# An eight-core diffusion transformer block: Silu, memsets, one weight cast and ten filler products moved or cut in the opening of the program

## The chip, the cores and the metric

The kernel runs on the 8 cores of one Trainium2 chip, each core on one batch element. All cores run the same program and read the same weights from HBM; nothing is exchanged between them. The metric is the device time in microseconds (us) of the slowest core, the median of several executions.

Engine names as the profile has them: PE is TensorE (matmuls; PEld its weight loads), DVE is VectorE, ACT is ScalarE, POOL is GpSimd, SP is the engine whose queue issues the DMA transfers.

## The reference

Four transformer layers (0 to 3), each with self attention, cross attention to a context of 77 tokens, and a feed-forward part. A core's `x` is 256 tokens by 256 features, in two tiles of 128 tokens ("tok 0" and "tok 1"). Each part begins with a layer norm, whose gain and shift come from the condition vector:

```python
g = (c @ gw + gb)[:, None, :]            # layer 0; layer 1 is alike
bt = (c @ bw + bb)[:, None, :]
attn_in = _ln(x, lw, lb) * (1.0 + g) + bt
...
mod = jax.nn.silu(c) @ W_ada + b_ada      # layers 2 and 3
h1 = _modulate(_ln(x), sh_msa, sc_msa)
qkv = h1 @ W_qkv + b_qkv
```

In layer 0 queries and keys are also rotated (rope). Silu of the condition vector is thus needed by layers 2 and 3 alone, whose condition products come far down the program (POOL's `multiply_mod` waits for it there).

## The kernel before

**Precision.** A float32 matrix product is made of three float16 products: every operand is split into a high part (the cast to float16) and a low part (the rest). For weights ACT makes the high part (`high_weights`, line 927) and POOL the low part (`low_weights`, line 1535); two chunks, `DVE_CHUNKS = range(1, 3)`, have their low part made by DVE (line 1416).

**Weights.** They stream in chunks of 128 x 1024 float32 (512 KB) through 5 slots of `staging`. `CHUNKS` gives the order: chunk 0 is the condition matrix of the first norm ("mod 0"), chunks 1 to 8 are the weights of layer 0's self attention, then mod 1 and so on. I call the weight chunks w0, w1, w2 ... from here: w0 holds queries of heads 0 to 7, w1 their keys, w2 values, w3 queries of heads 8 to 15, w4 their keys. SP issues the transfer of a chunk once its slot's last chunk has been read by both ACT and POOL (or DVE). In the four text tables, `c25` means the cast or the low part of entry 25 of `CHUNKS`, which is the first chunk of layer 1's self attention.

**Order.** Nothing is scheduled at run time: each engine works through a list in order (`PE_TEXT`, `ACT_TEXT`, `DVE_TEXT`, `POOL_TEXT`) after a short opening written out in code, and waits at semaphores. Whoever waits holds up all that stands behind it on its engine. A `Z` entry in `PE_TEXT` is filler: `Z616` is 16 products of zeros into bank 6 (128 x 512, result unused), which keep PE busy; the opening has `IDLE_FIRST = 8` more just ahead of it.

**The opening.** DVE takes the statistics of `x` and normalises it (`xn`); PE transposes `xn` (line 668) and then does its 8 + 16 filler products (line 660). DVE multiplies mod 0 by the condition (line 1454), sums it (line 1387) and forms gain and shift (lines 1395 to 1408). Then comes the first norm step: `hidden_of` on DVE (line 1193), `high_hidden` on ACT (lines 946, 950, 952; once for tok 0 and once for tok 1), `low_hidden` on DVE (line 1152). ACT casts `EARLY_CHUNKS = 2` weight chunks (w0, w1) ahead of that step and w2 to w4 behind it. POOL makes rstd (line 1557), clears `zeros`, makes the low part of w0, sets the constant columns of `values` and clears `keys_c`, and then makes the low parts of w3 and w4. PE's first real group, `qa000` (queries 0, tok 0), needs the hidden state of tok 0 and w0.

**The rotation.** `by_tables` on DVE (line 1237) multiplies a group of queries or keys by the cosine and sine tables. The cosine results lie in four buffers, so the fifth group has to wait until the first one is done with (queries: by POOL's `low_turned_queries`, `Xa00` in `POOL_TEXT`, line 1566):

```python
if r >= TERMS:
    wait_turned(dve, ROTATIONS[r - TERMS])
```

`POOL_TEXT` begins `c6 c7 Xa00 c8 Xa10 m0.1 c10 ...`; the fifth group in DVE's order is `ka10`.

**Silu.** ACT makes exp(-c) near the start (line 1086). DVE's three steps (lines 1424, 1426, 1428: add 1, reciprocal, multiply by c) stand at the entry `silu` of `DVE_TEXT`, in the middle of layer 0's self attention:

```
Nb00 Ta01 Da20 Ta60 Ta11 Ma31 Ma21 Ma51 Ta70 Ma41 Da01 Ra20 Da30 silu Ta51 Ta41 Ra30 Ra01 Ta21 Da21 Ma71 Ta31 Ma61
```

Here T is the low part of turned probabilities, R of heads, M a row maximum, D the division of heads. PE is at `Z713 Wa212` (13 filler products, then heads times values) at that time. POOL's list near it is `c17 m1.0 c18 c19 c20 Pb00 c21`, where m1.0 is the product of the first condition chunk of layer 1 and Pb00 the rstd of the next norm; ACT's is `Aa00 c25 Hb00`, with the next norm step behind the cast of c25.

Of the kernel before, what the change touches and what calls it, by code (L numbers as in the profile page):

```python
# [40 lines left out]
PROBS, TURNED = 4, 4  # L41
IDLE_FIRST = 8
FIRST_CHUNKS = 5
EARLY_CHUNKS = 2
DVE_CHUNKS = range(1, 3)


# [50 lines left out]


PE_TEXT = """  # L100
Z616 qa000 ka001 ka012 xa003 ya004 qa105 ka100 ya011 xa102 ka113 qa015 Sa0042 ya101 ya110 qa113 va012 va115 xa113
Sa2002 va001 xa013 Ta004 Ta100 Ta202 Ta303 va104 Sa4002 Wa003 Wa101 Ra003 Ta400 Sa0142 Ra101 Ta505 Oa00 Sa6030 Oa10
Ta011 Nb004 Ta112 Wa205 Ta603 Sa2140 Ta701 Sa4153 Ra202 Z703 Wa010 Ta214 Wa301 Ta313 Oa20 Ta410 Ta512 Ra015 Ra301
Z713 Wa212 Sa6101 Oa01 Ra215 Oa30 Wa114 Ta612 Ta713 Ra111 Kb100 Kb004 Wa315 Hb0021 Vb103 zb004 Oa11 Ra310 zb105 Oa21
# [81 lines left out]
def name_of(op, st, i=0, tok=0):  # L186
    return f"{op}{LETTERS[st.index]}{i:x}{tok}"
# [82 lines left out]
WEIGHT_CHUNKS = [c for c in CHUNKS if c[0] == "w"]  # L270
# [50 lines left out]
def build(nc, A, out, vec_at):  # L321
    with ExitStack() as ctx:
# [211 lines left out]
        def out_view(st, tok):  # L534
            return bank(out_name(st, tok))[:, 0:D]
# [26 lines left out]
        def slot_of(c):  # L562
            return CHUNKS.index(c) % SLOTS

        def chunk_arrived(c):
            return 16 * (CHUNKS.index(c) // SLOTS + 1)
# [10 lines left out]
        def staged(c):  # L577
            return staging[:, slot_of(c), 0:chunk_columns(c)]
# [345 lines left out]
        def _(act):  # L924
            def high_weights(c):
                act.wait_ge(chunk_in[slot_of(c)], chunk_arrived(c))
                nc.scalar.copy(chunk_out(c, HI), staged(c)).then_inc(weights_high, 1)  # L927
# [11 lines left out]
            def high_hidden(st, tok):  # L939

                name = name_of("H", st, 0, tok)
                cut = tok_cut(tok)
                act.wait_ge(mod_ready, mods_needed(st))
                act.wait_ge(product_made, made(name, 1))
                g = bank(name, 1)[:, 0:P]
                nc.scalar.activation(g, g, ACT.Identity, bias=shift[:, st.layer, norm_of(st), 1:2],
                                     scale=gain[:, st.layer, norm_of(st), 1:2]).then_inc(affine_act, 1)

                act.wait_ge(affine_dve, AFFINE[name])
                nc.scalar.copy(hidden[:, HI, 0, cut], bank(name, 0)[:, 0:P]).then_inc(hidden_high, 1)  # L950
                act.wait_ge(affine_act, HIDDEN_HIGH[name])
                nc.scalar.copy(hidden[:, HI, 1, cut], g).then_inc(hidden_high, 1)
# [133 lines left out]
            nc.scalar.activation(cond[:, 1], cond[:, 0], ACT.Exp, scale=-1.0).then_inc(silu_exp, 1)  # L1086
            for c in WEIGHT_CHUNKS[0:EARLY_CHUNKS]:
                high_weights(c)
            for tok in range(TT):
                high_hidden(STAGES[0], tok)  # L1090
            for c in WEIGHT_CHUNKS[EARLY_CHUNKS:FIRST_CHUNKS]:
                high_weights(c)
# [52 lines left out]
        def _(dve):  # L1145
# [21 lines left out]
            def normalise(st, tok):  # L1167
                dve.wait_ge(rstd_made, POWERS[name_of("P", st, 0, tok)])
                source = out_view(STAGES[st.index - 1], tok) if st.index else x[:, tok]
                nc.vector.tensor_scalar(xn[:, tok], source.rearrange("p (d c) -> p d c", d=DT), mv[:, tok, 0:1],  # L1170
                                        rstd[:, tok:tok + 1], ALU.subtract, ALU.mult).then_inc(xn_made, 1)
# [249 lines left out]
            def silu():  # L1421

                dve.wait_ge(silu_exp, 1)
                nc.vector.tensor_scalar(cond[:, 1], cond[:, 1], 1.0, None, ALU.add).then_inc(silu_step, 1)
                dve.wait_ge(silu_step, 1)
                nc.vector.reciprocal(cond[:, 1], cond[:, 1]).then_inc(silu_step, 1)
                dve.wait_ge(silu_step, 2)
                nc.vector.tensor_tensor(cond[:, 1], cond[:, 1], cond[:, 0], ALU.mult).then_inc(silu_step, 1)
# [20 lines left out]
                add_eps(STAGES[0], tok, tok + 1)  # L1449
            for tok in range(TT):  # L1450
                normalise(STAGES[0], tok)
            dve.wait_ge(cond_in, 16)
            dve.wait_ge(chunk_in[slot_of(first)], chunk_arrived(first))
            nc.vector.tensor_tensor(staged(first).rearrange("p (j k) -> p j k", j=4),
# [10 lines left out]

            for name in DVE_ORDER:
                if name == "silu":
                    silu()
                    make_masks()
                    continue  # L1470
                if name == "x1":
# [59 lines left out]
        def _(pool):  # L1531
            def low_weights(c):
                n = WEIGHT_CHUNKS.index(c) + 1
                pool.wait_ge(weights_high, n)
                nc.gpsimd.tensor_tensor(chunk_out(c, LO), staged(c), chunk_out(c, HI), ALU.subtract)\  # L1535
                    .then_inc(weights_low, 1)
                pool.wait_ge(weights_low, low_counts(n)[1])
                pool.sem_inc(slot_free[slot_of(c)], 1)
# [32 lines left out]
            for tok in range(TT):  # L1571
                powers(STAGES[0], tok, tok + 1)
            nc.gpsimd.memset(zeros[:], 0.0).then_inc(zeros_set, 1)
            low_weights(WEIGHT_CHUNKS[0])
            for big, one in ((True, 64), (False, 16)):
                nc.gpsimd.memset(values[big][:, HI, :, :, one:one + 2], 1.0)
                nc.gpsimd.memset(values[big][:, LO, :, :, one:one + 2], 0.0)
# [1 line left out]
                nc.gpsimd.memset(values_c[big][:, LO, :, one:one + 2], 0.0)  # L1579

            nc.gpsimd.memset(keys_c[:], 0.0).then_inc(buffers_set, 1)
            for n in range(1, FIRST_CHUNKS):
                if n not in DVE_CHUNKS:
                    low_weights(WEIGHT_CHUNKS[n])
# [142 lines left out]
```

## Time and profile before

| | us |
|---|---|
| median of 3 runs | 424.83 (424.82 to 424.99) |
| the profiled execution, its own time | 424.94 |
| its span on core 0, the slowest | 423.1 |
| spans of cores 1 to 7 | 417.8, 419.3, 415.8, 416.7, 419.5, 416.3, 418.1 |

| engine, core 0 | busy us | share |
|---|---|---|
| PE | 355.7 | 84% |
| DVE | 320.3 | 76% |
| ACT | 293.6 | 69% |
| POOL | 171.1 | 40% |

The span runs from the first to the last instruction on a core; the execution's own time is 1.84 us longer. All rows below are of core 0 unless a group says otherwise. Times in rows are us from the start of the span.

### The profile page before, as it was taken

To read this page: it belongs to the slowest core of one execution; us is meant where nothing else is said; L and a number is where in the kernel's file an instruction comes from. 1 tells how busy PE (TensorE), PEld (TensorE's weight loads), DVE (VectorE), ACT (ScalarE), POOL (GpSimd) and SP (SyncE) were. 2 spreads that over 40 slices of the span, in tenths; PEclk is the share of its full clock that TensorE was granted. 3 is DMA by queue.
4 is the path that set the end of the run, shared out by engine and by line. 5 is a ranking of instruction groups with operands and counts; after the bars stand their busy time and mean duration, and the time that the engine had idled before them with its cause. 6 is when DMAs were issued, how large, how long until landed. Compare 5 with 4: busy or idle time off the path is not lost.

```text
span 423.1 us, 11345 instructions; the slowest of 8 cores (415.8 to 423.1 us)
## 1 busy us (share of the span) xinstructions
PE 355.7 (84%) x4260; PEld 262.5 (62%) x4260; DVE 320.3 (76%) x758; ACT 293.6 (69%) x729; POOL 171.1 (40%) x116
## 2 busy tenths in 40 slices
PE   0999788979889898888997977988878978887787
PEld 0585456756668686667875955456655654655556
DVE  2689999978974668999786557799765558987852
ACT  1667789356897998884765575488695767956853
POOL 1699746864388599752000066200060440000010
PEclk9999999999999999999999898699898999999999
DMA  6982651711567556461000025400030000000000
GB/s 151 298 258 85 216 185 50 194 58 51 164 200 225 162 161 191 150 225 52 4 2 0 3 69 182 149 3 0 4 100 3 0 2 2 2 2 2 1 3 25
DMA packets 11780, 38.40 MB, mean 91 GB/s; under 512 B 1303, under 2 KB 2768, under 8 KB 11728
## 3 DMA queue, kind: packets, MB, share of 16 engines
q1 hardware_dynamic: 11728, 37.69, 28.9%
q8 instruction: 35, 0.57, 0.5%
q14 instruction: 17, 0.14, 0.1%
HBM read 37.42 MB, written 0.26 MB: 89 GB/s over the span
## 4 chain that ended last, share of the span: by engine, by line
PE 36%; DVE 31%; POOL 10%; ACT 10%; issue 8%; DMA 2%; SPq 0%; DVEq 0%; POOLq 0%; ACTq 0%
PE bank L582 8%; PE bank L584 7%; PE bank L583 7%; DVE turned L1152 7%; DVE neg_max L1344 6%; POOL ff_w L1535 5%; PE bank L660 4%; PE bank L813 3%; ACT probs L1059 3%; PE bank L782 2%; DVE heads L1367 2%; POOL self_w L1535 2%; POOL cross_w L1535 2%; DMA ident<-in_ident 2%; DVE mod_raw L1387 2%
## 5 line engine op out<-in xcount | busy, mean ns | idle before, releaser
L1059 ACT ACTIVATE probs<-bank,neg_max 128x256 f32<-128x256 f32 (+1 forms) x256 | 82.9, 409 | 24.9 <-DVE neg_max L1344 21.9
L1557 POOL TENSOR_TENSOR rstd<-var_eps,minus_half 128x1 f32<-128x1 f32 x24 | 13.1, 548 | 151.0 <-DVE var_eps L1164 149.4
L1152 DVE TENSOR_TENSOR turned<-bank,turned 128x512 f16<-128x512 f32 (+1 forms) x96 | 63.4, 681 | 9.2 <-ACT turned L1070 8.5
L813 PE MATMUL bank<-ident,probs 128*128 128x128 f32 (+1 forms) x384 | 56.8, 279 | 6.4 <-ACT probs L1059 3.8
L1070 ACT CAST turned<-bank 128x512 f16<-128x512 f32 (+1 forms) x96 | 54.3, 600 | 10.7 <-PE bank L813 10.3
L1344 DVE TENSOR_REDUCE neg_max<-bank 128x2 f32<-128x512 f32 (+1 forms) x96 | 56.5, 612 | 4.3 <-PE bank L782 2.3
L1535 POOL TENSOR_TENSOR self_w<-staging,self_w 128x1024 f16<-128x1024 f32 x18 | 38.9, 2163 | 33.7 <-ACT self_w L927 32.8
L813 PEld LDWEIGHTS bank<-ident,probs 128*128 128x128 f32 (+1 forms) x384 | 42.1, 143 | 16.7 <-ACT probs L1059 8.9
L1535 POOL TENSOR_TENSOR cross_w<-staging,cross_w 128x1024 f16<-128x1024 f32 (+1 forms) x21 | 43.8, 2084 | 15.6 <-ACT cross_w L927 14.5
L1535 POOL TENSOR_TENSOR ff_w<-staging,ff_w 128x1024 f16<-128x1024 f32 x18 | 38.5, 2142 | 23.1 <-ACT ff_w L927 21.5
L660 PE MATMUL bank<-zeros 128*128 128x512 f16 x166 | 47.4, 422 | 0.0
L1152 DVE TENSOR_TENSOR tall<-bank,tall 128x256 f16<-128x256 f32 (+1 forms) x50 | 24.8, 503 | 14.3 <-ACT tall L1048 6.2
L582 PE MATMUL bank<-hidden,self_w 128*128 128x128 f16 x160 | 28.7, 224 | 2.0 <-DVE hidden L1152 2.0
L927 ACT CAST self_w<-staging 128x1024 f16<-128x1024 f32 x20 | 20.8, 1050 | 13.5 <-DMA staging<-in_w 8.4
L582 PEld LDWEIGHTS bank<-values,turned 128*128 128x128 f16 x256 | 21.7, 96 | 12.6 <-issue 8.8
L582 PE MATMUL bank<-values,turned 128*128 128x65 f16 (+1 forms) x256 | 24.3, 182 | 6.2 <-DVE turned L1152 5.5
L582 PE MATMUL bank<-hidden,ff_w 128*128 128x128 f16 x160 | 29.5, 227 | 0.0
L583 PE MATMUL bank<-hidden,ff_w 128*128 128x128 f16 x160 | 29.4, 227 | 0.0
L584 PE MATMUL bank<-hidden,ff_w 128*128 128x128 f16 x160 | 29.3, 227 | 0.0
L584 PE MATMUL bank<-hidden,self_w 128*128 128x128 f16 x160 | 28.7, 224 | 0.0
L583 PE MATMUL bank<-hidden,self_w 128*128 128x128 f16 x160 | 28.7, 224 | 0.0
L660 PEld LDWEIGHTS bank<-zeros 128*128 128x128 f16 x166 | 17.0, 106 | 16.7 <-issue 7.5
(203 smaller groups left out, 1121.4 us busy)
## 6 DMA issues: line engine op xcount, KB each, us to landing
staging<-in_w SPq DMA_DIRECT2D x58, 512.0 KB, 4.8
staging<-in_mod_w SPq DMA_DIRECT2D x11, 512.0 KB, 4.6
x<-in_x SPq DMA_DIRECT2D x1, 256.0 KB, 2.8
staging<-in_w SPq DMA_DIRECT2D x1, 256.0 KB, 3.0
out_dram<-x SPq DMA_DIRECT2D x2, 128.0 KB, 1.7
cond<-in_cond SPq DMA_DIRECT2D x1, 128.0 KB, 5.4
cos_t<-in_cos_t SPq DMA_DIRECT2D x1, 128.0 KB, 6.8
sin_t<-in_sin_t SPq DMA_DIRECT2D x1, 128.0 KB, 7.0
```

The costliest lines, as they stand in the source:

```text
L582: nc.tensor.matmul(o, left[HI], right[HI], start=start, stop=False)
L583: nc.tensor.matmul(o, left[HI], right[LO], start=False, stop=False)
L584: return nc.tensor.matmul(o, left[LO], right[HI], start=False, stop=stop)
L660: nc.tensor.matmul(banks[b][:], zeros[:, 0:P], zeros[:], start=True, stop=True)
L813: last = nc.tensor.transpose(bank(name)[0:n, i * P:(i + 1) * P], probs[:, ring, i * n:(i + 1) * n], ident[:])
L927: nc.scalar.copy(chunk_out(c, HI), staged(c)).then_inc(weights_high, 1)
L1059: last = nc.scalar.activation(probs[:, n % PROBS, r * w:(r + 1) * w], bank(name, k)[:, r * w:(r + 1) * w], ACT.Exp, bias=neg_max[:, n % 4, ...
L1070: nc.scalar.copy(turned[0:n, UNITS[name] % TURNED, HI], bank(name)[0:n]).then_inc(turned_high, 1)
L1152: return nc.vector.tensor_tensor(o, src, high, ALU.subtract)
L1344: nc.vector.tensor_reduce(neg_max[:, n % 4, 0:st.per], s, AXX, ALU.max, negate=True).then_inc(max_made, 1)
L1535: nc.gpsimd.tensor_tensor(chunk_out(c, LO), staged(c), chunk_out(c, HI), ALU.subtract)\
L1557: nc.gpsimd.tensor_tensor(rstd[:, tok:tok + 1], var_eps[:, tok:tok + 1], minus_half[:, 0:1], ALU.pow).then_inc(rstd_made, 1)
```

## The change

Four edits, all in the opening, one of them taking work out of the middle:

1. DVE's three Silu steps move from the entry `silu` to the place right after `xn`, ahead of the product with mod 0. (The entry stays in the table and now makes the masks only.)
2. POOL's memsets of `values`, `values_c` and `keys_c` move ahead of the low part of w0.
3. `EARLY_CHUNKS` is 1 for 2: ACT casts only w0 ahead of the first norm step, and w1 after it.
4. `Z606` for `Z616`: with the 8 of the opening 14 filler products for 24.

```diff
-EARLY_CHUNKS = 2
+EARLY_CHUNKS = 1
...
-Z616 qa000 ka001 ka012 xa003 ya004 qa105 ka100 ...
+Z606 qa000 ka001 ka012 xa003 ya004 qa105 ka100 ...
...
                 normalise(STAGES[0], tok)
+            silu()
             dve.wait_ge(cond_in, 16)
...
                 if name == "silu":
-                    silu()
                     make_masks()
...
             nc.gpsimd.memset(zeros[:], 0.0).then_inc(zeros_set, 1)
-            low_weights(WEIGHT_CHUNKS[0])
             for big, one in ((True, 64), (False, 16)):
...
             nc.gpsimd.memset(keys_c[:], 0.0).then_inc(buffers_set, 1)
+            low_weights(WEIGHT_CHUNKS[0])
             for n in range(1, FIRST_CHUNKS):
```

On ACT at the start of the program (`self_w` is the region that the weights of self attention are cast into, `hidden` the normed state), before:

```order
L1086 ACTIVATE cond<-cond 128x256
L927 CAST self_w<-staging 128x1024 x2
L946 ACTIVATE bank<-bank,shift,gain 128x128
L950 CAST hidden<-bank 128x128
L952 CAST hidden<-bank 128x128
```

and now:

```order
L1086 ACTIVATE cond<-cond 128x256
L927 CAST self_w<-staging 128x1024
L946 ACTIVATE bank<-bank,shift,gain 128x128
L950 CAST hidden<-bank 128x128
L952 CAST hidden<-bank 128x128
```

The cast of w1 has gone behind both norm steps; four casts stand there for three.

On DVE at the start of the program (`cond` holds the condition vector, `staging` mod 0), now:

```order
L1170 TENSOR_SCALAR xn<-x,mv,rstd 128x256 x2
L1424 TENSOR_SCALAR cond<-cond 128x256
L1426 RECIPROCAL cond<-cond 128x256
L1428 TENSOR_TENSOR cond<-cond 128x256
L1455 TENSOR_TENSOR staging<-staging,cond 128x1024
L1387 TENSOR_REDUCE mod_raw<-staging 128x4
```

and the place in layer 0's self attention where these three rows stood before, between the division of heads and the low parts of turned probabilities:

```order
L1367 TENSOR_TENSOR heads<-bank,recips 128x256
L1424 TENSOR_SCALAR cond<-cond 128x256
L1426 RECIPROCAL cond<-cond 128x256
L1428 TENSOR_TENSOR cond<-cond 128x256
L1206 TENSOR_REDUCE pair_mask<-vec 128x1 x2
L1152 TENSOR_TENSOR turned<-bank,turned 128x512 x2
```

The three Silu rows are now ahead of the product with mod 0 and no longer ahead of the low parts.

## Rows read from the trace of the kernel before

**Rows 1.** Timeline of PE's fillers: start, us, engine, line, operation, tiles, count

```profile
11.31 7.85 PE L660 MATMUL bank<-zeros 128*128 128x512 f16 x24
```

**Rows 2.** Timeline of POOL, DVE and ACT in the opening; brackets: idle before, releaser

```profile
14.07 2.12 POOL L1535 TENSOR_TENSOR self_w<-staging,self_w 128x1024 f16<-128x1024 f32 x1 [7.79 <-ACT self_w L927]
16.93 2.18 POOL L1581 MEMSET keys_c<- 128x2496 f16 x1
19.44 2.73 POOL L1535 TENSOR_TENSOR self_w<-staging,self_w 128x1024 f16<-128x1024 f32 x1 [0.33 <-ACT self_w L927]
...
5.85 0.58 DVE L1170 TENSOR_SCALAR xn<-x,mv,rstd 128x256 f32<-128x256 f32 x1
10.20 1.23 DVE L1454 TENSOR_TENSOR staging<-staging,cond 128x1024 f32<-128x1024 f32 x1 [3.77 <-DMA staging<-in_mod_w]
13.12 0.16 DVE L1395 TENSOR_TENSOR mod_sum<-mod_raw,vec 128x4 f32<-128x4 f32 x1 [0.44 <-DMA vec<-in_vectors]
17.59 2.59 DVE L1416 TENSOR_TENSOR self_w<-staging,self_w 128x1024 f16<-128x1024 f32 x2
...
6.67 0.42 ACT L1086 ACTIVATE cond<-cond 128x256 f32<-128x256 f32 x1 [4.65 <-DMA cond<-in_cond]
12.95 1.04 ACT L927 CAST self_w<-staging 128x1024 f16<-128x1024 f32 x1 [5.86 <-DMA staging<-in_w]
15.84 0.42 ACT L946 ACTIVATE bank<-bank,shift,gain 128x128 f32<-128x128 f32 x1
17.17 2.19 ACT L927 CAST self_w<-staging 128x1024 f16<-128x1024 f32 x2
```

**Rows 3.** DMA issue of w3, at 10.76 us: count, size, us to landing

```profile
staging<-in_w SPq DMA_DIRECT2D x1, 512.0 KB, 7.5
```

**Rows 4.** Timeline, Xa00 on POOL and the start of ka10 on DVE

```profile
29.89 1.16 POOL L1566 TENSOR_TENSOR queries<-ff_w,queries 128x512 f16<-128x512 f32 x1 [0.18 <-ACT keys L971]
31.14 0.69 DVE L1237 SCALAR_TENSOR_TENSOR ff_w<-bank,cos_t 128x512 f32<-128x512 f32 x1 [0.41 <-PE bank L584]
```

**Rows 5.** The same two places on core 4

```profile
29.27 1.16 POOL L1566 TENSOR_TENSOR queries<-ff_w,queries 128x512 f16<-128x512 f32 x1 [0.18 <-POOL self_w L1535]
30.52 0.69 DVE L1237 SCALAR_TENSOR_TENSOR ff_w<-bank,cos_t 128x512 f32<-128x512 f32 x1 [1.68 <-PE bank L584]
```

**Rows 6.** Timeline of DVE and PE around Silu

```profile
67.60 0.28 DVE L1424 TENSOR_SCALAR cond<-cond 128x256 f32<-128x256 f32 x1
67.92 1.75 DVE L1426 RECIPROCAL cond<-cond 128x256 f32<-128x256 f32 x1
69.70 2.01 DVE L1428 TENSOR_TENSOR cond<-cond 128x256 f32<-128x256 f32 x1
...
69.27 2.97 PE L660 MATMUL bank<-zeros 128*128 128x512 f16 x13
73.26 0.19 PE L582 MATMUL bank<-values,turned 128*128 128x65 f16 x1 [1.01 <-DVE turned L1152]
```

**Rows 7.** Timeline of POOL in the same stretch: m1.0, c18, Pb00

```profile
69.09 2.35 POOL L1545 TENSOR_TENSOR staging<-staging,cond 128x1024 f32<-128x1024 f32 x1 [3.62 <-DMA staging<-in_mod_w]
71.39 2.31 POOL L1535 TENSOR_TENSOR ff_w<-staging,ff_w 128x1024 f16<-128x1024 f32 x1
...
78.84 0.55 POOL L1557 TENSOR_TENSOR rstd<-var_eps,minus_half 128x1 f32<-128x1 f32 x1 [0.18 <-POOL ff_w L1535]
```

**Rows 8.** Timeline of ACT at c25, and the DMA issue of c25 at 78.73 us

```profile
85.77 1.04 ACT L927 CAST self_w<-staging 128x1024 f16<-128x1024 f32 x1 [4.94 <-PE bank L857]
...
staging<-in_w SPq DMA_DIRECT2D x1, 512.0 KB, 6.9
```

**Rows 9.** The DMA issue of c25 on core 2, at 78.75 us

```profile
staging<-in_w SPq DMA_DIRECT2D x1, 512.0 KB, 3.7
```

**Rows 10.** Windows: busy time of five engines, granted clock, DMA share, GB/s; core 0

```profile
295.00:300.00 5.00, 4.79 (x73) 3.51 (x75) 2.91 (x11) 1.43 (x5) 0.00 (x0) 0.66 0.01 3
```

**Rows 11.** The same window on core 5

```profile
295.00:300.00 5.00, 4.55 (x51) 2.85 (x48) 3.91 (x12) 3.42 (x14) 0.55 (x1) 1.00 0.00 0
```

More of the change, by code:

```diff
@@ L100 @@
 PE_TEXT = """
-Z616 qa000 ka001 ka012 xa003 ya004 qa105 ka100 ya011 xa102 ka113 qa015 Sa0042 ya101 ya110 qa113 va012 va115 xa113
+Z606 qa000 ka001 ka012 xa003 ya004 qa105 ka100 ya011 xa102 ka113 qa015 Sa0042 ya101 ya110 qa113 va012 va115 xa113
 Sa2002 va001 xa013 Ta004 Ta100 Ta202 Ta303 va104 Sa4002 Wa003 Wa101 Ra003 Ta400 Sa0142 Ra101 Ta505 Oa00 Sa6030 Oa10
```

## Prediction, made before the changed kernel ran

> **What bounds the kernel now.** I read the spans of all cores first: core 0 decides with 423.1 us, 3.6 more than the next core (419.5). Then the chain of work that ended last on core 0. Its opening is the load of the identity, PE's transposes, the 24 filler products, and PE at work without a gap up to 39.6 us; so PE looks like the bound of the opening, and the fillers like its price. Then I read the timeline of each engine there, and this is what the reader is to see: being on the chain does not mean that a shorter chain ends earlier. The engine that runs second may be right behind.
>
> PE's fillers end near 19.0 us [rows 1], and the first real product starts then. What it needs was there sooner: the low part of w0 at 16.19 us [rows 2]. So PE wastes some 2 us. But DVE's `ka10` starts at 31.14 us, after idling, and POOL's `Xa00` ends at 31.05 [rows 4]. The code makes `ka10`, the fifth rotation, wait for exactly that (four cosine buffers). The profile names a PE product as the releaser; core 4 settles it: there POOL ends at 30.43, DVE starts at 30.52, and DVE had idled for 1.68 us [rows 5]. Five of the eight cores show the same 0.09 us between the two. From 31.14 us DVE works without a pause for over 10 us. The opening is therefore paid by POOL's queue, and POOL's queue in turn (w3, w4, a bias, c6, c7, Xa00) runs back to back from the low part of w3, which starts at 19.44 [rows 2]. That one waits for ACT's cast of w3, and the cast waits for the transfer: issued at 10.76 us, landed 7.5 later, at 18.26 [rows 3].
>
> **Ten filler products and the order on ACT.** A filler of 512 columns takes 0.427 us at 1.2 GHz and 0.213 at 2.4: the 7.85 us of the 24 [rows 1] are 12 of the one and 12 of the other, so the clock rose at about 16.4 us. Nothing in the change lies ahead of that on PE, so 14 fillers end at 11.31 + 12 x 0.427 + 2 x 0.213 = 16.86 us, and PE is 2.13 us earlier. It finds its inputs: ACT casts w0 until 13.99, goes to the norm steps at once (they took from 15.84 to 17.17, 1.33 us, for both tokens [rows 2]) and ends them at 15.3 to 16.2 instead of 17.17. Casts of w1 and w2 follow (1.04 us each), to 17.3 or 18.2. Then w3, which lands at 18.26 as before. So nothing here moves POOL's start on w3, whether PE gains 2.1 us or not.
>
> What does move is its length. The low part of w3 took 2.73 us where that of w0 took 2.12 [rows 2]: DVE was still making the low part of w2 until 20.18, both reading SBUF. Now DVE makes w1 and w2 from 16.4 us on, 2.59 us for both [rows 2], 16.8 if the norm steps are later, and is done by 19.0 to 19.4. The 0.6 us is saved. `Xa00` ends at 30.45, `ka10` starts at 30.5: **the opening gives 0.60 us**, not 2.1. The other 1.5 us of PE's lead become waits: PE reaches the first scores at about 30.0 and needs `Xa00`.
>
> **The memsets.** They took from 16.35 to 19.11 on POOL [rows 2] while POOL had 0.33 us to wait anyway. Now they run from 6.3 to about 9.1, in the 7.79 us that POOL idled ahead of w0. They cost nothing, and by themselves bring nothing, because w3's cast ends at 19.36.
>
> **Silu at the start.** exp(-c) is ready at 7.09 us. Then 0.28 + 1.75 + about 0.28 us (the third step's 2.01 at its old place has a wait in it, below) is done by 9.5, and DVE was idle until mod 0 arrived at 10.20 [rows 2, 6]. That is the free case. The other bound: `keys_c` is being cleared from about 6.9 to 9.1. The second `xn` step took 0.58 us [rows 2] beside the clearing of `zeros`, against 0.28 for the add of the same size beside nothing [rows 6], so a memset may hold such a step up. Then Silu ends near 11.3 and the product with mod 0 starts 1.1 us late, of which the 0.44 us wait for the vectors [rows 2] takes up a part: 0.7 late, norm steps done by 15.8, w2 cast by 17.8, still ahead of w3's landing at 18.26. Cost nothing in either case, with 0.5 us to spare in the second.
>
> The Trainium skill (SBUF — State Buffer, Who interferes with whom) has the second case as the rule: a `tensor_scalar` in a two-port mode is shut out for the whole of a GpSimd instruction, a memset too. By it Silu ends at 11.3 rather than 9.5. The 2.01 us of the multiply agree with its rule for two SBUF inputs.
>
> **Silu gone from the middle.** DVE spent 67.60 to 71.71 us on it, 4.1 us, of which 1.7 us were the multiply waiting until POOL's m1.0 ended at 71.44 [rows 6, 7]. The chain of waits has all 4 us. What is behind it: PE waits 1.01 us for DVE at 73.26, but its 13 fillers ran until 72.24 [rows 6], so PE can gain only 1.0. Next, the norm's rstd `Pb00` starts at 78.84, straight behind POOL's own c20 [rows 7]; POOL started m1.0 when its transfer arrived, so POOL does not care about DVE, except that c18 took 2.31 for 2.12 us because DVE's multiply slipped in ahead: 0.18 us. `Pb00` is 0.18 earlier, and DVE and PE 0.64 (DVE's normalise step started 0.5 after rstd was done). Next, ACT: it idles 4.94 us ahead of c25 until 85.77, with the norm step behind it [rows 8]. The releaser named is PE, but c25 has nothing to do with that; its transfer was issued when POOL ended c20, 78.73, and took 6.9 us, to 85.6. So the whole kernel waits here for a transfer that hangs on POOL. From Silu's 4 us, **0.18 us** arrive for sure. The same transfer took 3.7 us on core 2 [rows 9]; if it is shorter on core 0, the PE side counts too. Bounds 0.18 and 0.64; I take 0.3, nearer to the low one.
>
> **The sum.** 0.60 + 0.30 = 0.90 us off the span of 423.1, which is 422.2; the profiled execution's own time would be 424.94 - 0.90 = 424.04. It stands 0.11 above the median, so the median becomes 423.9. Everything behind hangs on queues in a fixed order, so I let the 0.9 us pass to the end.
>
> **The rivals.**
> - *Larger: core 0's bad luck is redrawn.* Core 0 is slowest because c25 took 3.2 us longer than on core 2 [rows 8, 9], and because its clock was at half in stretches that others do not have: 0.66 of full speed on average over 295 to 300 us against 1.00 on core 5, up to 5 x 0.34 = 1.7 us [rows 10, 11]. If the new timing ends either, 1.7 to 3.2 us more go: 420.7 to 422.2; below about 419 core 5 and core 2 would decide. Against it: three runs within 0.17 us, so the luck repeats.
> - *Nothing: the opening's 0.6 us is lost.* If the lock of Silu's add and an unabsorbed wait bring ACT's norm steps 0.5 us later than I have them, w3's cast slips and DVE's low part of w2 again lies over POOL's w3. 0.2 us for Silu stays: 424.6. Decides if POOL's third low part takes over 2.5 us or starts after 19.7.
> - *Slower: the clock.* One more half-clock stretch on core 0, from a shift of PE's busy time or from its new waits around 30 us, costs 1.7 us [rows 10] against 0.9 gained: 425.6. It decides from one added stretch on. Against it: PE's wait of 1.01 us at 73.26 [rows 6] is as long as the new ones, and full speed went on behind it.
> - *PE was the bound after all:* if `ka10` does not hang on `Xa00`, the opening gives 2.1 us and the total is 422.4. Rows 5 speak against it.
>
> **How the numbers follow.** A no-change and a change of this kernel can be told apart from about 0.2%, 0.85 us. Likeliest 423.9, chance 0.45, own range 423.5 to 424.2, which straddles the 0.2% line (423.98): 0.25 for faster, 0.2 for same. Larger 0.22 and PE-bound 0.06: faster. Nothing 0.15: same. Slower 0.12. So faster 0.53, same 0.35, slower 0.12. The range: from 421.0 (most of the redraws) to 425.3.
>
> **What would show it.** After: fillers x14 ending near 16.9 and the first product right behind; POOL's low part of w3 at 19.4 with 2.1 us; `Xa00` ending near 30.45 and DVE's line 1237 starting 0.09 later; DVE's add in Silu 0.28 or about 2 us long; c18 at 2.1; ACT's c25 still behind an idle of 4 us or more, near 85.0. Wrong if w3's transfer lands at another time than 18.3, if c25 lands soon after issue, or if the half-clock stretches of core 0 are other ones; and the deciding core may be another.

## The result: slower by 0.38%, and the profile after

Over 22 executions of each kernel the changed kernel took 426.19 us (median, 424.90 to 429.09) and the kernel before 424.91 (422.46 to 428.08). The ratio is 1.0038, with an interval of 1.0022 to 1.0054: **slower by 1.6 us**. The forecast was 423.9 us, range 421.0 to 425.3, with 0.53 on faster. The measured time lies outside the range. Ratios, intervals and mean spans below leave out the slow executions, in which the cores of one die took clearly longer (one of these 22); medians and spreads have them in.

The 22 executions of before also show what the first three did not. Those lay within 0.17 us of each other; the 22 spread over 5.6 us. And no core decides: in the other 21 executions of the changed kernel, each of the eight cores was the slowest in two to four. So below I use, beside the slowest core's time, the **mean span of the eight cores, averaged over the executions of a kernel**. It repeats to about 0.1 to 0.3 us (standard error), and for the kernel before it came out at 418.94, 419.21 and 418.95 us in three sets on the experiments' chips. The changed kernel has 420.75 ± 0.19, about 1.7 us more. The loss is on all cores, not a worse draw for one: core by core the average is 1.3 to 2.6 us above that of the same core in those three sets together (419.04 us over 88 executions).

The profiled execution of the changed kernel (its own time 425.93 us) is shown by its slowest core, 7. First the head of its profile page:

```profile
span 424.0 us, 11325 instructions; the slowest of 8 cores (415.6 to 424.0 us)
PE 355.5 (84%) x4250; PEld 261.5 (62%) x4250; DVE 323.3 (76%) x758; ACT 294.2 (69%) x729; POOL 170.9 (40%) x116
```

PE lost ten instructions (4250 for 4260), the ten fillers. DVE's count is the same, 758, but it is busy 3.0 us longer than on core 0 of before (323.3 for 320.3). A vector instruction that waits for a port counts as busy. Part of that sum is such waiting, as the timeline of DVE on core 7 shows (start, us, engine, line, operation, tiles; brackets: idle before and releaser; these columns hold for all timelines below):

```profile
5.29 3.80 DVE L1170 TENSOR_SCALAR xn<-x,mv,rstd 128x256 f32<-128x256 f32 x2 [0.61 <-POOL rstd L1557]
9.01 0.27 DVE L1424 TENSOR_SCALAR cond<-cond 128x256 f32<-128x256 f32 x1
9.32 1.75 DVE L1426 RECIPROCAL cond<-cond 128x256 f32<-128x256 f32 x1
11.11 0.43 DVE L1428 TENSOR_TENSOR cond<-cond 128x256 f32<-128x256 f32 x1
11.45 1.22 DVE L1455 TENSOR_TENSOR staging<-staging,cond 128x1024 f32<-128x1024 f32 x1
12.71 1.22 DVE L1387 TENSOR_REDUCE mod_raw<-staging 128x4 f32<-128x1024 f32 x1
14.07 2.00 DVE L1395 TENSOR_TENSOR mod_sum<-mod_raw,vec 128x4 f32<-128x4 f32 x1
16.10 0.16 DVE L1404 SCALAR_TENSOR_TENSOR gain<-mod_sum,vec 128x2 f32<-128x2 f32 x1
...
16.37 0.16 DVE L1408 TENSOR_TENSOR shift<-mod_tmp,mod_sum 128x2 f32<-128x2 f32 x1
```

These rows answer to the DVE part of [rows 2]. Two durations stand out. The pair of `xn` steps takes 3.80 us (the pair took 1.10 on every core of before). And `mod_sum`, four numbers a partition, takes 2.00 us for the 0.16 of [rows 2]. Hardly a gap is left between the steps: the 3.77 us that DVE idled ahead of the product with mod 0 are gone. Beside them POOL on core 7:

```profile
5.72 0.52 POOL L1573 MEMSET zeros<- 128x512 f16 x1
6.18 0.16 POOL L1575 MEMSET values<- 128x64 f16 x1
...
6.71 0.13 POOL L1578 MEMSET values_c<- 128x32 f16 x1
6.77 2.18 POOL L1580 MEMSET keys_c<- 128x2496 f16 x1
13.93 2.12 POOL L1535 TENSOR_TENSOR self_w<-staging,self_w 128x1024 f16<-128x1024 f32 x1 [4.98 <-ACT self_w L927]
21.06 2.66 POOL L1535 TENSOR_TENSOR self_w<-staging,self_w 128x1024 f16<-128x1024 f32 x1 [5.01 <-ACT self_w L927]
```

The burst of ten memsets runs from 5.72 to 8.95 without a gap, and the second `xn` ends at 9.09. The low part of w0 runs from 13.93 to 16.05, and `mod_sum`, which starts 0.14 us behind it, ends at 16.07. I call this a lock: DVE's instruction stands until POOL's is done. The first lock is that of the memsets on `xn`, the second that of w0's low part on whatever DVE does beside it. The low part of w3 starts at 21.06 for 19.44 [rows 2], 5.01 us after POOL had finished the last one (2.8 us of memsets and 0.33 of waiting lay there before). ACT says why:

```profile
12.81 1.04 ACT L927 CAST self_w<-staging 128x1024 f16<-128x1024 f32 x1 [5.60 <-DMA staging<-in_w]
16.57 0.43 ACT L946 ACTIVATE bank<-bank,shift,gain 128x128 f32<-128x128 f32 x1 [2.71 <-DVE shift L1408]
...
18.00 3.92 ACT L927 CAST self_w<-staging 128x1024 f16<-128x1024 f32 x4
```

ACT stands idle for 2.71 us ahead of the norm step, with the casts of w1 to w4 queued behind it. It casts them back to back from 18.00; the third of them, w3's, ends just ahead of POOL's start at 21.06. In before, on core 0, w3's cast waited for its transfer (18.26 us, [rows 3]). Now the transfer is there (18.72 us on core 7) and the cast waits for the norm step. Then PE, POOL and DVE on core 7:

```profile
11.07 5.46 PE L660 MATMUL bank<-zeros 128*128 128x512 f16 x14
17.91 0.22 PE L582 MATMUL bank<-hidden,self_w 128*128 128x128 f16 x1 [1.37 <-DVE hidden L1152]
...
31.46 1.16 POOL L1566 TENSOR_TENSOR queries<-ff_w,queries 128x512 f16<-128x512 f32 x1 [0.18 <-ACT queries L966]
...
32.72 0.69 DVE L1237 SCALAR_TENSOR_TENSOR ff_w<-bank,cos_t 128x512 f32<-128x512 f32 x1 [1.34 <-issue]
```

The fillers end at 16.53 and PE then waits 1.37 us. `Xa00` ends at 32.62 and `ka10` starts 0.10 us later: the link of [rows 4, 5] still holds, but all of it is 1.6 us later than on core 0 of before, where I had forecast 0.6 earlier.

The chain of waits on core 7, in order of time (start, us, what), tells the same story in one view:

```profile
3.52 0.75 DVE bn L1155 x2
...
5.81 3.28 DVE xn L1170
9.09 0.21 DVE cond L1424
9.32 1.76 DVE cond L1426
...
11.45 1.23 DVE staging L1455
12.71 1.23 DVE mod_raw L1387
...
14.07 2.01 DVE mod_sum L1395
```

On core 0 of before the opening's chain was the identity's load and PE's fillers. It is now DVE from 3.5 us on.

Where the second lock strikes differs by core, since it depends on when w0 landed. On core 4 it hit the product with mod 0 itself; DVE, then POOL:

```profile
11.55 3.15 DVE L1455 TENSOR_TENSOR staging<-staging,cond 128x1024 f32<-128x1024 f32 x1
...
11.25 2.36 POOL L1535 TENSOR_TENSOR self_w<-staging,self_w 128x1024 f16<-128x1024 f32 x1 [2.21 <-ACT self_w L927]
```

It starts 0.3 us after POOL and takes 3.15 us where it takes 1.22 alone: it stood until about 13.5, close to POOL's end at 13.61. On core 1, where w0 landed first, it hit the last step of Silu, which takes 0.42 us alone, so that the product started at 13.42 only; DVE, then POOL:

```profile
11.11 2.39 DVE L1428 TENSOR_TENSOR cond<-cond 128x256 f32<-128x256 f32 x1
...
11.09 2.12 POOL L1535 TENSOR_TENSOR self_w<-staging,self_w 128x1024 f16<-128x1024 f32 x1 [2.15 <-ACT self_w L927]
```

On seven of the eight cores one step was held up by 0.4 to 2.0 us: Silu's last on one, the product on one, `mod_sum` on five. Only on core 5, where w0 came late (its low part started at 14.66), were all of them through in time.

**What the middle shows.** Silu is gone from there; POOL and ACT on core 7, to compare with [rows 7, 8]:

```profile
70.19 2.35 POOL L1545 TENSOR_TENSOR staging<-staging,cond 128x1024 f32<-128x1024 f32 x1 [4.16 <-DMA staging<-in_mod_w]
72.49 2.13 POOL L1535 TENSOR_TENSOR ff_w<-staging,ff_w 128x1024 f16<-128x1024 f32 x1
...
79.75 0.55 POOL L1557 TENSOR_TENSOR rstd<-var_eps,minus_half 128x1 f32<-128x1 f32 x1 [0.18 <-POOL ff_w L1535]
...
84.11 1.05 ACT L927 CAST self_w<-staging 128x1024 f16<-128x1024 f32 x1 [2.82 <-DMA staging<-in_w]
```

c18 takes 2.13 us for 2.31, as forecast: 2.30 to 2.32 on all cores of before, 2.13 to 2.15 on all cores of after. From the start of `Xa00` to that of `Pb00` the mean over eight cores is 48.26 us for 48.39, 0.13 less: Silu's 4 us of DVE time bring almost nothing to POOL's queue. c25 still waits for its transfer, but on core 7 that landed 4.4 us after its issue and not 6.9 [rows 8]: the cast starts at 84.11 for 85.77, behind an idle of 2.82 us, and not near 85.0 behind 4 us or more as forecast. In the mean over the cores it starts at 83.53 for 81.94, 1.6 us later, so the loss of the opening is still there.

### The profile page after: what moved, and what is told of

Its sections match the earlier page's. It is cut to its first block, busy times and chain, and to the rows that moved or that the text cites. A ratio compares the mean times of both kernels' runs of the same rounds, so it can differ in the third digit from the quotient of the medians.

```text
span 424.0 us, 11325 instructions; the slowest of 8 cores (415.6 to 424.0 us)
## 1 busy us (share of the span) xinstructions
PE 355.5 (84%) x4250; PEld 261.5 (62%) x4250; DVE 323.3 (76%) x758; ACT 294.2 (69%) x729; POOL 170.9 (40%) x116
## 4 chain that ended last, share of the span: by engine, by line
PE 35%; DVE 31%; POOL 10%; ACT 10%; issue 8%; DMA 4%; DVEq 0%; ACTq 0%; POOLq 0%
PE bank L582 8%; PE bank L584 7%; PE bank L583 7%; DVE neg_max L1344 6%; POOL ff_w L1535 6%; DVE turned L1152 5%; PE bank L813 3%; ACT probs L1059 3%; PE bank L660 2%; PE bank L782 2%; DMA staging<-in_mod_w 2%; POOL cross_w L1535 2%; DVE heads L1367 2%; DVE mod_raw L1387 2%; DVE xn L1170 2%
## 5 line engine op out<-in xcount | busy, mean ns | idle before, releaser
L660 PE MATMUL bank<-zeros 128*128 128x512 f16 x156 | 45.2, 424 | 0.0
L582 PE MATMUL bank<-hidden,ff_w 128*128 128x128 f16 x160 | 29.0, 225 | 0.0
L583 PE MATMUL bank<-hidden,ff_w 128*128 128x128 f16 x160 | 28.9, 225 | 0.0
L584 PE MATMUL bank<-hidden,ff_w 128*128 128x128 f16 x160 | 28.8, 225 | 0.0
L583 PE MATMUL bank<-hidden,self_w 128*128 128x128 f16 x160 | 28.6, 223 | 0.0
L584 PE MATMUL bank<-hidden,self_w 128*128 128x128 f16 x160 | 28.6, 223 | 0.0
L1545 POOL TENSOR_TENSOR staging<-staging,cond 128x1024 f32<-128x1024 f32 x10 | 23.6, 2356 | 9.3 <-DMA staging<-in_mod_w 8.2
```

The costliest lines, as they stand in the source:

```text
L582: nc.tensor.matmul(o, left[HI], right[HI], start=start, stop=False)
L583: nc.tensor.matmul(o, left[HI], right[LO], start=False, stop=False)
L584: return nc.tensor.matmul(o, left[LO], right[HI], start=False, stop=stop)
L660: nc.tensor.matmul(banks[b][:], zeros[:, 0:P], zeros[:], start=True, stop=True)
L1545: nc.gpsimd.tensor_tensor(s, s, cond[:, 0 if c[1] < 2 else 1].unsqueeze(1).to_broadcast([P, 4, D]), ALU.mult).then_inc(mod_multiplied, 1)
```

## Experiments

e1 to e4, e5 to e8, and e9 to e11 ran in three sets, each with the kernel before on the same chip. The first table is times: the median of this kernel and of before, the ratio with its interval, and the mean span over eight cores of both, averaged over the executions.

| kernel | us | before | ratio (95%) | mean span | before |
|---|---|---|---|---|---|
| e1_no_memsets | 424.99 | 424.87 | 1.0000 (0.9977 to 1.0023) | 419.65 ± 0.31 | 418.94 |
| e2_no_silu | 424.93 | 424.87 | 1.0000 (0.9977 to 1.0023) | 419.42 ± 0.17 | 418.94 |
| e3_silu_only | 425.66 | 424.87 | 1.0005 (0.9979 to 1.0031) | 418.94 ± 0.14 | 418.94 |
| e4_memsets_only | 425.31 | 424.87 | 1.0013 (0.9996 to 1.0030) | 419.56 ± 0.28 | 418.94 |
| e5_hold | 425.03 | 424.78 | 1.0010 (0.9990 to 1.0029) | 420.25 ± 0.21 | 419.21 |
| e6_early_only | 424.60 | 424.78 | 1.0004 (0.9982 to 1.0026) | 419.29 ± 0.13 | 419.21 |
| e7_no_early | 425.24 | 424.78 | 1.0011 (0.9982 to 1.0039) | 420.03 ± 0.17 | 419.21 |
| e8_no_memsets_hold | 424.44 | 424.78 | 0.9975 (0.9951 to 0.9999) | 418.95 ± 0.27 | 419.21 |
| e9_again | 424.70 | 424.88 | 0.9989 (0.9963 to 1.0014) | 418.75 ± 0.27 | 418.95 |
| e10_616 | 425.82 | 424.88 | 1.0020 (0.9988 to 1.0052) | 418.97 ± 0.18 | 418.95 |
| e11_silu_back | 425.89 | 424.88 | 1.0007 (0.9979 to 1.0034) | 418.94 ± 0.21 | 418.95 |

The second table is the opening, read from the timelines of all eight cores of each profiled execution. Columns: the `xn` pair's duration; mean starts of the product with mod 0, of the norm step on ACT, of POOL's low parts of w0 and w3, of PE's first product and of `Xa00`; and on how many of the eight cores Silu's last step in the opening, the product or a small step from `mod_sum` to `shift` was held up by over 0.4 us. The mean `Xa00` of one execution moves by some tenths with the arrival of the transfers.

| kernel | xn | product | norm | w0 low | w3 low | PE first | Xa00 | held |
|---|---|---|---|---|---|---|---|---|
| before | 1.10 | 9.32 | 14.96 | 13.02 | 18.92 | 17.31 | 29.19 | 3 |
| after | 3.80 | 12.03 | 16.21 | 13.09 | 20.76 | 17.67 | 31.10 | 7 |
| e1_no_memsets | 1.10 | 9.80 | 14.30 | 12.82 | 19.40 | 16.06 | 29.55 | 5 |
| e2_no_silu | 3.80 | 9.46 | 14.46 | 12.56 | 19.30 | 16.09 | 29.55 | 6 |
| e3_silu_only | 1.10 | 10.16 | 15.25 | 12.99 | 19.15 | 17.33 | 29.48 | 6 |
| e4_memsets_only | 3.80 | 9.77 | 14.94 | 12.92 | 18.78 | 17.61 | 29.06 | 4 |
| e5_hold | 3.80 | 11.68 | 14.96 | 15.01 | 19.47 | 17.39 | 29.85 | 0 |
| e6_early_only | 1.10 | 8.99 | 13.70 | 13.09 | 18.99 | 17.39 | 28.97 | 2 |
| e7_no_early | 3.80 | 11.77 | 16.07 | 12.71 | 19.61 | 17.42 | 30.24 | 8 |
| e8_no_memsets_hold | 1.10 | 9.94 | 13.62 | 13.74 | 19.21 | 16.18 | 29.09 | 0 |
| e9_again | 1.10 | 9.64 | 13.33 | 13.42 | 18.99 | 15.80 | 28.87 | 0 |
| e10_616 | 1.10 | 9.59 | 13.39 | 13.49 | 19.05 | 17.03 | 28.93 | 0 |
| e11_silu_back | 1.10 | 9.56 | 13.40 | 13.52 | 19.21 | 16.03 | 29.09 | 0 |

**e1_no_memsets: the change without its memset part.** `low_weights(WEIGHT_CHUNKS[0])` goes back ahead of the memsets.

```diff
             nc.gpsimd.memset(zeros[:], 0.0).then_inc(zeros_set, 1)
+            low_weights(WEIGHT_CHUNKS[0])
...
             nc.gpsimd.memset(keys_c[:], 0.0).then_inc(buffers_set, 1)
-            low_weights(WEIGHT_CHUNKS[0])
```

> The changed kernel with one edit undone: the memsets stand behind POOL's low part of w0 again. Theory A (a lock between DVE and POOL: the burst of memsets holds up DVE's second xn step, so that the sum of the modulation meets POOL's low part of w0): both xn steps take 1.1 us together, Silu ends near 9.5, mod_sum takes 0.16 us at about 13.1, the norm steps on ACT start near 14, POOL starts its second weight chunk near 19.4 or earlier, mean start of Xa00 over the cores 28.6 to 29.2 (before 29.2, changed kernel 31.1); time 0.5 to 1.5 us under before. Theory B (the order on ACT and the fewer fillers are to blame: the casts of w1 to w3 stand behind the norm steps): Xa00 stays near 31, time as the changed kernel, 1.3 us over before.

The `xn` pair is back at 1.10 us, the norm step 1.9 us earlier than after's, the mean span 1.1 us less. But `Xa00` comes at 29.55 for the 28.6 to 29.2 expected, and the kernel is not faster than before, where 0.5 to 1.5 us were expected: on five cores the lock by w0's low part strikes all the same, as on core 3 (DVE, then POOL):

```profile
12.06 0.16 DVE L1395 TENSOR_TENSOR mod_sum<-mod_raw,vec 128x4 f32<-128x4 f32 x1 [0.80 <-DMA vec<-in_vectors]
...
12.52 2.00 DVE L1408 TENSOR_TENSOR shift<-mod_tmp,mod_sum 128x2 f32<-128x2 f32 x1
...
12.38 2.12 POOL L1535 TENSOR_TENSOR self_w<-staging,self_w 128x1024 f16<-128x1024 f32 x1 [6.09 <-ACT self_w L927]
```

**e2_no_silu: the change with Silu left in the middle.** The line `silu()` goes from behind `normalise` back to the branch `if name == "silu"`.

```diff
                 normalise(STAGES[0], tok)
-            silu()
...
                 if name == "silu":
+                    silu()
                     make_masks()
```

> The changed kernel with Silu back in the middle. Theory A in its narrow form (xn ends at 9.0, before mod 0 lands at about 10): the product with mod 0 starts at 10.2 on cores where mod 0 lands late, mod_sum stands ahead of POOL's low part of w0 and takes 0.16 us there; Xa00 starts near 29; time 0 to 0.7 us under before. If the memsets alone were enough (Silu's 2.4 us not needed for the collision), mod_sum takes 2 us here too and Xa00 starts near 31. Theory B: Xa00 near 31 too, but with mod_sum at 0.16 us.

The burst alone still makes `xn` 3.80 us, but mod 0 lands between 7.8 and 10.3 us in this run, so only part of the delay reaches the product (9.46). `mod_sum` or `shift` is held on six cores, which was expected to go with an `Xa00` near 31 and does not: it is at 29.55, and 29 was expected without the lock. The mean span is 1.3 us less than after's. Each of e1 and e2 thus takes most of the loss away: the two delays add up only when both are there, because the first, 2.7 us, lies mostly inside DVE's idle time when Silu does not fill it.

**e3_silu_only and e4_memsets_only: one edit each, on the kernel before.** Both leave `EARLY_CHUNKS = 2` and `Z616`.

> Before with Silu moved alone. Theory A: POOL is idle when Silu runs, Silu is done by 9.5, the opening stays as it was (Xa00 at 29.2 on average); in the middle c18 takes 2.12 for 2.31 us and DVE no longer holds PE up; time 0.2 to 1 us under before. Theory B: the same.

> Before with the memsets moved alone. Theory A: xn takes 3.8 us and ends at 9.0, which the wait for mod 0 until 10.2 hides, except on cores where mod 0 lands before 9; mod_sum 0.16 us; Xa00 within 0.3 us of before (29.2 on average); time within 0.5 us of before. Theory B: the same.

Neither can be told from before by its ratio. Silu alone leaves the mean span where it was (418.94 and 418.94), although it puts the mean product 0.8 us later: Silu ends at 9.8 to 10.6 us, and mod 0 lands before that on some cores. The gain of 0.2 to 1 us expected of it is not seen. The memsets alone show 0.6 us more in mean span, two standard errors, and the lock on four cores, where 0.16 us for `mod_sum` was expected on all.

**e5_hold: the changed kernel without the second lock.** POOL waits for the modulation to be made (the semaphore `mod_ready`, which DVE raises behind `shift`) before it starts on w0.

```diff
+            pool.wait_ge(mod_ready, 1)
             low_weights(WEIGHT_CHUNKS[0])
```

> The changed kernel, and POOL waits for the first gain and shift (mod_ready) before it makes the low part of w0. Theory A (DVE's mod_sum or shift, with two SBUF inputs, is shut out while POOL makes the low part of w0, and ACT's casts of w1 to w3 stand behind that): on every core mod_sum and shift take 0.16 us, the norm step on ACT starts at 14.9 to 15.3 on average (changed kernel 16.2) though POOL's low part of w0 starts later (near 15 for 13.1), POOL starts w3 near 19.6 (20.8), Xa00 starts near 30 (31.1); mean span over the cores 0.8 to 1.5 us under that of the changed kernel (420.75). Theory C (Silu and the xn steps held up by the memsets make the norm late by themselves; the low part of w0 does not matter): norm step at 16 or later, Xa00 at 31 or later, since POOL's queue has been pushed back too.

On core 4, DVE, POOL and ACT:

```profile
14.34 0.16 DVE L1395 TENSOR_TENSOR mod_sum<-mod_raw,vec 128x4 f32<-128x4 f32 x1
...
15.04 2.12 POOL L1535 TENSOR_TENSOR self_w<-staging,self_w 128x1024 f16<-128x1024 f32 x1 [5.83 <-DVE shift L1408]
19.48 2.65 POOL L1535 TENSOR_TENSOR self_w<-staging,self_w 128x1024 f16<-128x1024 f32 x1 [2.31 <-ACT self_w L927]
...
15.00 0.43 ACT L946 ACTIVATE bank<-bank,shift,gain 128x128 f32<-128x128 f32 x1 [3.27 <-DVE shift L1408]
```

`mod_sum` is 0.16 us on every core, so the 2.00 were the lock and not the instruction. The norm step comes 1.25 us earlier than after's and `Xa00` as much. The mean span falls by only 0.5 (420.75 to 420.25), and stays 1.0 above before. So the second lock is about a third of the loss by this measure, less than I expected (0.8 to 1.5), and its error of about 0.3 us is large beside it. The rest is the first lock with Silu behind it: the product still starts at 11.68. e8, below, has the same wait and its memsets behind w0's low part, and ran on the same chip: 418.95 for 420.25, so the place of the memsets alone is worth 1.3 us there.

**e6_early_only and e7_no_early: the cast of w1.** e6 is before with `EARLY_CHUNKS = 1`, e7 is after with `EARLY_CHUNKS = 2`.

> Before with EARLY_CHUNKS = 1 alone. Theory A with the cover: in the kernel before the cast of w1 stands ahead of the norm step on ACT and hides the lock (on three of eight cores of the profile shift took 2 us there already, and nothing followed from it). Without it the norm step starts at mod_ready: earlier on the cores where the lock does not strike (13.4), at 14.5 to 16 where it does; three casts follow it for two. Xa00 within 0.5 us of before relative to the arrival of w0, mean span over the cores 0 to 0.7 us over before (418.94). If the order on ACT is what costs the changed kernel its time, whatever happens on DVE: Xa00 1.5 us later and the mean span 1 to 2 us over before.

> The changed kernel with the cast of w1 ahead of the norm step again (Silu, memsets and fewer fillers stay). Theory A: mod_sum is still late and locked (norm step at 16.2 on average), but w1 is cast already, so only two casts follow: POOL starts w3 1 us sooner than in the changed kernel (19.8 for 20.8), Xa00 near 30.1; mean span 0.7 to 1.2 us under the changed kernel. If only the lateness of DVE counts: no difference to the changed kernel.

e6 has its norm step at 13.70 for 14.96 and yet `Xa00` only 0.2 earlier and the mean span unchanged: the early norm step is worth nothing to POOL's queue, as the prediction had it. e7 has the same late norm step as after (16.07 for 16.21), but w1 is already cast when it starts, so w3's low part comes 1.15 us sooner and the mean span is 0.7 less. The cast of w1 ahead of the norm step was the cover that made a late modulation cheap.

**e8_no_memsets_hold, and e9_again, the same kernel a second time.** e1 with the wait of e5: both locks gone.

> A candidate: the changed kernel with the memsets back behind the low part of w0 and with POOL waiting for mod_ready. Theory A: mod_sum and shift 0.16 us everywhere, norm step at 13.2 to 13.6 on average, POOL starts w3 at 18.7 or as it lands, Xa00 at 28.7 to 29.0; mean span 0.3 to 1 us under before (418.94). Theory C: the same opening. If the opening is bound by arrivals of the transfers alone, Xa00 stays at 29.2 to 29.5 and the time is that of before.

> The kernel of the last candidate (memsets behind w0, POOL waits for mod_ready, Silu early, w1 cast behind the norm step, 14 fillers) measured a second time, since its interval of 0.9951 to 0.9999 ends close to 1. Theory A: ratio 0.996 to 1.000, mean span over the cores 0.1 to 0.6 us under before. If the first result was chance: ratio 1.000 or above.

On core 0 of e8, DVE and POOL:

```profile
5.51 1.10 DVE L1170 TENSOR_SCALAR xn<-x,mv,rstd 128x256 f32<-128x256 f32 x2 [0.61 <-POOL rstd L1557]
7.14 0.29 DVE L1424 TENSOR_SCALAR cond<-cond 128x256 f32<-128x256 f32 x1 [0.52 <-ACT cond L1086]
...
10.15 1.23 DVE L1455 TENSOR_TENSOR staging<-staging,cond 128x1024 f32<-128x1024 f32 x1 [0.47 <-DMA staging<-in_mod_w]
...
14.30 2.13 POOL L1535 TENSOR_TENSOR self_w<-staging,self_w 128x1024 f16<-128x1024 f32 x1 [7.83 <-ACT self_w L927]
...
19.63 2.14 POOL L1535 TENSOR_TENSOR self_w<-staging,self_w 128x1024 f16<-128x1024 f32 x1 [0.28 <-ACT self_w L927]
```

On this core it is the opening that the prediction described for the free case, to 0.2 us: Silu starts at 7.14, the product at 10.15 behind a wait for mod 0, w3's low part 2.14 us long and not 2.73. The mean span is 1.8 and 2.0 us below after's: all of the loss is recovered. Against before it is 0.9975 and 0.9989; the first interval ends at 0.9999 and the second holds 1, and in mean span the two are 0.3 and 0.2 us below before, no more than the error: a gain is possible, but not shown.

**e10_616: e8 with 24 first fillers again.** `Z606` becomes `Z616`.

> The candidate with 24 fillers again for 14. Theory A, in which the opening hangs on POOL's queue and Xa00: the first real product 1 to 2 us later, Xa00 at the same time within 0.2 us relative to the start of w3's low part, the mean span within 0.4 us of the candidate. If PE bounds the opening: Xa00's follower ka10 and everything behind it 1 to 2 us later, mean span 1 to 2 us longer.

PE's first product is 1.2 us later (17.03 for 15.80), and `Xa00` starts at 28.93 for 28.87: the ten fillers are worth nothing at the place that counts. The mean span differs by 0.2, less than its error. So the forecast's claim that PE's lead turns into waits is borne out.

**e11_silu_back: e8 with Silu in the middle.**

> The candidate with Silu in the middle again. At the start Silu sits between the arrival of the condition vector (near 7) and mod 0 and lets the product with mod 0 start at 9.5 to 10.5 at the earliest; without it that product starts as mod 0 lands, up to 1.8 us earlier on cores where it lands at 8. In the middle it costs DVE 4 us, of which 0.2 to 0.6 us should reach the end. Theory A: opening (Xa00) 0 to 0.5 us earlier, stretch from Xa00 to the table load near 118 us 0.2 to 0.6 us longer, time the same within 0.4 us. If Silu's 4 us in the middle do reach the end: 1 us or more slower.

418.94 for 418.75 (e9, same chip) and 418.95 in mean span: the move of Silu is worth 0 to 0.2 us with an error of about 0.3, even where it is free of charge. `Xa00` is not the 0 to 0.5 us earlier that was expected (29.09 for 28.87 and 29.09); the stretch from there to `Pb00` is 0.4 us longer (48.27 for 47.89 and 47.84).

## Why the prediction was wrong

**The bound of the opening: right.** `ka10` hangs on `Xa00`, and `Xa00` on POOL's queue from w3 on. In before DVE was idle ahead of `ka10` and started it 0.09 us after `Xa00` on all eight cores, not on five; over the profiled executions of all 13 kernels this holds for 100 of 104 cores. e10 shows that PE's fillers are off it. The rival that PE was the bound is out.

**The failed step: "Cost nothing in either case, with 0.5 us to spare in the second", together with "They cost nothing" of the memsets.** Three things are wrong in it.

*The victim.* I let the memsets hold up Silu's add. They held the second `xn` step first: it had shown 0.58 us beside the one memset of `zeros` [rows 2], and I read that as the price. But it was held as long as a memset ran, and the ten now run without a gap, so the price was the burst, 2.7 us. The Silu steps all queue behind it. Up to Silu's end my locked case still came out near on core 7, though with the wrong step held: it said 11.3, and the product started at 11.45 (Silu's last step takes 0.42 us alone, where I had 0.28). The mean over the cores is 12.03.

*The second lock.* I did not ask what POOL does when the delayed product and `mod_sum` finally run. In before the small steps on DVE mostly missed w0's low part; I had read it on core 0 only, where `mod_sum` is done at 13.28 and POOL starts at 14.07. On core 3 of before the same lock can be seen (DVE, then POOL):

```profile
11.17 2.11 DVE L1408 TENSOR_TENSOR shift<-mod_tmp,mod_sum 128x2 f32<-128x2 f32 x1
...
11.13 2.12 POOL L1535 TENSOR_TENSOR self_w<-staging,self_w 128x1024 f16<-128x1024 f32 x1 [4.42 <-ACT self_w L927]
```

With the product 1 to 4 us later, core by core, seven cores run into it instead of three. On core 7 it is 1.84 of the 2.2 us by which the norm steps end later than my latest case (18.00 for 15.8). The Trainium skill (SBUF — State Buffer, Who interferes with whom) states both locks: a vector instruction in a two-port mode against any GpSimd instruction, and one with two SBUF inputs against a GpSimd instruction that reads SBUF. The traces agree with both: 3.80 for 1.10 us, and 2.00 for 0.16. I applied the rule to one instruction, and not to the whole sequence behind it.

*The cover.* The slack of 0.5 us was that of w3's transfer on core 0, landing at 18.26. It was the slack of a core whose transfers came late: on cores 3 and 6 of before w3's low part started at 16.86 and 16.81. And `EARLY_CHUNKS = 1` moved one cast behind the norm step. I counted that cast, but against core 0's transfer alone. e6 and e7 tell the two apart: free where the modulation is early, 0.7 us where it is late.

**The sum.** "The opening gives 0.60 us" was measured as a loss of 1.9 us at `Xa00`, in the mean over cores, and 1.7 us of it reached the mean span. The saving in the length of w3's low part did not come either: 2.60 for 2.53 in the mean, since DVE's low part of w2 still lay over it. It came in e8 and e9 (2.13 and 2.14), where both locks are gone, and there `Xa00` is 0.1 and 0.3 us ahead of before (29.09 and 28.87 for 29.19), not 0.6: w3's low part starts a little later (19.21 and 18.99 for 18.92), and 0.6 was core 0's price. On cores 1, 2 and 4 of before w3's low part took 2.14 to 2.16 us and had nothing to save.

**Silu gone from the middle: borne out as far as it can be measured.** 0.18 to 0.64 was forecast and 0.3 taken. c18 takes 2.12 to 2.16 us on every core of the eight kernels with Silu in the opening, and 2.30 to 2.32 on 38 of the 40 cores of the five with it in the middle. Between `Xa00` and `Pb00` after shows 0.13 us, but single executions differ by more than that. Five of the 104 cores (two each in e4 and e6, one in e10) took 51.0 to 52.0 us there for 47.3 to 49.4 on all others; on just these five the granted clock averaged 0.83 to 0.87 over 40 to 50 us for 1.00. (PE had worked there without a gap from 15 to 40 us; so it had on core 0 of before, whose clock stayed at 1.00.) Without them the eight kernels with Silu in the opening average 48.1 us and the five with it in the middle 48.4, a difference of 0.3. In mean span e8 and e9 against e11 show 0 to 0.2.

**The rivals.** "Nothing" named the right mechanism and its own marks, w3's low part over 2.5 us or starting after 19.7. Measured: 2.66 and 21.06 on core 7. It had the norm steps 0.5 us later than the forecast and ended at no change, as it asked only how the 0.6 us could be lost, not whether the opening could become longer than before; they were 2.2 us later than my latest case on core 7. "Slower: the clock" is not the main cause: the mean granted clock over the executions is 0.975 for after and 0.975 to 0.976 for before. The five cores above, whose clock fell, did take about 3 us longer, but no core of after shows that at that place. Over the cores and executions of before a core whose mean clock is 0.001 lower takes 0.25 us longer; by that estimate the clock makes at most 0.3 of the 1.7 us. "Larger: redrawn" is what every execution does, without the gain that it was to bring: on core 0 of after c25's transfer took 3.4 us for 6.9, the cast started at 84.20 for 85.77, and the core still took 423.7 us. Its other half, a clock worse on core 0 than elsewhere, was read from one window: over the whole span core 0 had 0.975 and core 1, with 417.8 us, 0.971. "The luck repeats" was wrong, and the three runs it rested on agreed by chance.

**What stays open.** The gains of e1, e2, e5 and e7 over after in mean span (1.1, 1.3, 0.5 and 0.7 us) sum to more than the whole, as they should where delays hide one another, but each has an error of about 0.3. The experiments ran on three chips, and on which chip after ran is not known. Also open is why e5, with `Xa00` 0.7 us behind before, is 1.0 us behind in mean span, e4, with `Xa00` 0.1 ahead, 0.6 behind, and e6 the same as before with `Xa00` 0.2 ahead. These differences are at the edge of the error.

## What to carry to other kernels

An idle stretch of GpSimd is not free room: before moving memsets or low parts into it, list what the vector engine runs in that time, ask of each instruction whether it shares the port, and follow the delay to the end of the queue, where it may run into the next long GpSimd instruction. A single short overlap in the trace is not the price of a burst, and the slack of one core is not that of the others; read a wait on all cores before calling it cover. Three runs that agree to 0.04% do not show that a kernel repeats: here a set of 22 spread over 1.3%, and the mean span of all cores told kernels apart that the slowest core's time could not.

## What the runs showed of the hardware that I had not expected

- A vector instruction of four or two numbers a partition (0.16 us alone) took up to 2.13 us when it started just behind a GpSimd `tensor_tensor` of 2.12 us. One of 128x256 took 2.39 us for 0.42 and one of 128x1024 3.15 for 1.22: all sizes were held, and what mattered was whether they started before or after.
- Ten memsets on GpSimd without a gap between them held one vector `tensor_scalar` for the whole 3.2 us. It did not get in between two of them: 3.80 us for the pair in all kernels with the burst, on all cores.
- The spread of the executions of the kernel before was 422.5 to 428.1 us, with single cores from 415.8 to 423.1 in one execution. The same transfers of 512 KB landed after 3.7 us on one core and 6.9 on another [rows 8, 9], and the slowest core was now one and now another.
